# Reciprocal square roots by a power on GpSimd in a two-layer Mamba, DeltaNet and expert kernel

### Which function is being tuned?

```python
def _layernorm(x, axis=-1, eps=1e-05):
    m = jnp.mean(x, axis=axis, keepdims=True)
    v = jnp.var(x, axis=axis, keepdims=True)
    return (x - m) / jnp.sqrt(v + eps)
...
            y = y * jax.nn.silu(z)
            y = y * jax.lax.rsqrt(jnp.mean(y * y, axis=-1, keepdims=True) + EPS) * norm_w
            return jnp.einsum('ble,ed->bld', y, w_out)
```

### What was edited?

The layer norms no longer take a bit shift, a subtraction from a constant and three refinement steps on VectorE. VectorE signals the variance, GpSimd adds epsilon and raises the sum to the power -0.5, and VectorE waits for that before it scales the rows. The root of the y norm goes to GpSimd in the same way, straight from the sum of squares, with epsilon times 512 added and the factor sqrt(512) put into the scaling on VectorE. On GpSimd the root of attn1's norm stands ahead of copy_with_bias(2), and the roots for the experts have the slot that they had on VectorE.

```diff
+            def norm_root(g, blk):
+                s = g % 2
+                pool.wait_ge(*mv_made[g](blk))
+                pool.tensor_tensor(rstd[s][:, :], v3(mv[s], B)[:, :, 1], eps_ln[:, :], ALU.add
+                                   ).then_inc(var_made[g].sem, 1)
+                pool.wait_ge(*var_made[g](blk))
+                pool.tensor_tensor(rstd[s][:, :], rstd[s][:, :], minus_half[:, :], ALU.pow
+                                   ).then_inc(rstd_made[g].sem, 1)
+
+            def start_ffn(g, blk):
+                norm_root(g, blk)
+                copy_with_bias(g, blk)
+
             def attn0(blk):
+                norm_root(0, blk)
...
+                    pool.wait_ge(*ysum_made(blk, r))
+                    pool.tensor_tensor(yst[:, 1:2], yst[:, 0:1], eps_y[:, :], ALU.add).then_inc(yvar_made.sem, 1)
+                    pool.wait_ge(*yvar_made(blk, r))
+                    pool.tensor_tensor(yst[:, 1:2], yst[:, 1:2], minus_half[:, 0:1], ALU.pow
+                                       ).then_inc(yrstd_made.sem, 1)
...
             def attn1(blk):
+                norm_root(2, blk)
                 copy_with_bias(2, blk)
                 for _ in range(len(AHEAD1)):
                     yield
 
             def ffn(y, blk, following, part=ALL):
                 for k in part:
-                    if following and k == FFN_SLOTS.index("norm_rows"):
+                    if following and k == FFN_SLOTS.index("norm_root"):
+                        norm_root(*following)
+                    elif following and k == FFN_SLOTS.index("norm_rows"):
                         copy_with_bias(*following)
                     yield
 
-            walk(pool, attn0, ffn, attn1, copy_with_bias)
+            walk(pool, attn0, ffn, attn1, start_ffn)
...
-            def rsqrt(blk, chain, y, v, tmp):
-
-
-
-                yi, vi = y.bitcast(I32), v.bitcast(I32)
-                chain.step(dve, blk, dve.tensor_scalar(yi, vi, 1, None, ALU.logical_shift_right))
-                chain.step(dve, blk, dve.tensor_scalar(yi, yi, -1.0, float(0x5F3759DF), ALU.mult, ALU.add))
-                for three in (3.0, 12.0, 768.0):
-                    if y.shape[-1] == 1:
-                        chain.step(dve, blk, dve.tensor_scalar(tmp, y, y, v, ALU.mult, ALU.mult))
-                    else:
-                        chain.step(dve, blk, dve.tensor_tensor(tmp, y, y, ALU.mult))
-                        chain.step(dve, blk, dve.tensor_tensor(tmp, tmp, v, ALU.mult))
-                    chain.step(dve, blk, dve.scalar_tensor_tensor(y, tmp, -three, y, ALU.add, ALU.mult))
-
             def norm(g, blk):
                 norm_sums(g, blk)
-                norm_root(g, blk)
                 norm_rows(g, blk)
 
             def norm_sums(g, blk):
-                s, chain = g % 2, dve_n[g]
+                s = g % 2
                 xg = v3(x_in_of[g], B)
                 if g == 0:
                     dve.wait_ge(x_in.sem, blk * 16 + 16)
@@ -915,26 +926,20 @@
                     dve.wait_ge(*x_done[g](blk, B - 1))
                 for r in range(B):
                     last = dve.bn_stats(v3(stats[s], B)[:, r, :], xg[:, r, :])
-                chain.step(dve, blk, last)
+                last.then_inc(dve_n[g].sem, 1)
+                dve.wait_ge(*dve_n[g](blk))
                 carry_wait()
                 for r in range(B):
                     last = dve.bn_aggr(v3(mv[s], B)[:, r, :], v3(stats[s], B)[:, r, :])
-                chain.step(dve, blk, last)
-                chain.step(dve, blk, dve.tensor_scalar(var_e[s][:, :], v3(mv[s], B)[:, :, 1], 1e-05, None, ALU.add))
-
-            def norm_root(g, blk):
-                s, chain = g % 2, dve_n[g]
-                rsqrt(blk, chain, rstd[s][:, :], var_e[s][:, :], rtmp[s][:, :])
-                chain.step(dve, blk, dve.tensor_scalar(rstd[s][:, :], rstd[s][:, :], 1 / RSQRT_SCALE, None,
-                                                       ALU.mult))
+                last.then_inc(mv_made[g].sem, 1)
 
             def norm_rows(g, blk):
-                s, chain = g % 2, dve_n[g]
+                s = g % 2
                 xg = v3(x_in_of[g], B)
+                dve.wait_ge(*rstd_made[g](blk))
                 for r in range(B):
                     dve.tensor_scalar(v3(xn[s], B)[:, r, :], xg[:, r, :], v3(mv[s], B)[:, r, 0:1],
                                       rstd[s][:, r:r + 1], ALU.subtract, ALU.mult).then_inc(xn_made[g].sem, 1)
-                chain.close()
...
-                    dve.wait_ge(*ysum_made(blk, r))
-                    c.step(dve, blk, dve.tensor_scalar(yst[:, 0:1], yst[:, 0:1], 1.0 / DI, 1e-05, ALU.mult, ALU.add))
-                    rsqrt(blk, c, yst[:, 2:3], yst[:, 0:1], yst[:, 1:2])
                     yield
                     dve.wait_ge(*out0_raw(blk, r))
-                    c.step(dve, blk, dve.tensor_scalar(res_a[:, :], A[3][:, 2 * NS:2 * NS + D], yst[:, 2:3],
-                                                       1 / RSQRT_SCALE, ALU.mult, ALU.mult))
+                    dve.wait_ge(*yrstd_made(blk, r))
+                    c.step(dve, blk, dve.tensor_scalar(res_a[:, :], A[3][:, 2 * NS:2 * NS + D], yst[:, 1:2],
+                                                       float(DI) ** 0.5, ALU.mult, ALU.mult))
```

More of the change, by code:

```diff
@@ L51 @@
 COST_LAMBDA = 1e-07
-RSQRT_SCALE = -8192.0
 RING = 8
@@ L161, in program @@
         iota8 = sb("iota8", P, NE)
-        eps_ln = sb("eps_ln", P, 1)
+        minus_half = sb("minus_half", P, B)
+        eps_ln = sb("eps_ln", P, B)
+        eps_y = sb("eps_y", P, 1)
         spare = sb("spare", P, 1)
@@ L176, in program @@
         mv = [sb(f"mv{s}", P, B, 2) for s in range(2)]
-        var_e = [sb(f"var_e{s}", P, B) for s in range(2)]
         rstd = [sb(f"rstd{s}", P, B) for s in range(2)]
-        rtmp = [sb(f"rtmp{s}", P, B) for s in range(2)]
         area_v = sb("area_v", P, 2 * B * (P + CONV - 1))
@@ L286, in program @@
         hT_made = [signal(f"hT{g}_made", B) for g in range(4)]
-        dve_n = [Chain(ctx, nc, f"dve_n{g}", 15) for g in range(4)]
-        dve_a0 = Chain(ctx, nc, "dve_a0", 1 + 1 + 2 * XM + B * 15)
+        dve_n = [signal(f"dve_n{g}", 1) for g in range(4)]
+        mv_made = [signal(f"mv{g}_made", 1) for g in range(4)]
+        var_made = [signal(f"var{g}_made", 1) for g in range(4)]
+        rstd_made = [signal(f"rstd{g}_made", 1) for g in range(4)]
+        dve_a0 = Chain(ctx, nc, "dve_a0", 1 + 1 + 2 * XM + B * 6)
         dt_exp = signal("dt_exp", 1)
@@ L323, in program @@
         ysum_made = signal("ysum_made", B)
+        yvar_made = signal("yvar_made", B)
+        yrstd_made = signal("yrstd_made", B)
         yg_turned = signal("yg_turned", B)
@@ L373, in program @@
         outf_raw = [signal(f"outf_raw{y}", 2) for y in range(2)]
-        res_made = [signal(f"res_made{g}", 1) for g in range(4)]
         def bc(ap, *shape):
@@ L501, in _ @@
             clear(parity[:, :], 0.0)
+            clear(minus_half[:, :], -0.5)
             clear(eps_ln[:, :], 1e-05)
+            clear(eps_y[:, :], DI * 1e-05)
             clear(tails[:, :, :, :])
@@ L1216, in ffn @@
                         norm_sums(*following)
-                    elif slot == "norm_root" and following:
-                        norm_root(*following)
                     elif slot == "norm_rows" and following:
```

### What did one profiled run look like?

How to read it: one execution, slowest core, us unless ns; L and a number is a source line. 1 busy time by engine, 2 the same in 40 slices (tenths; PEclk the granted TensorE clock), 3 DMA queues, 4 the chain that set the end, 5 groups by cost and what they waited for, 6 DMA issues and landing times.

```text
span 2054.8 us, 28928 instructions
## 1 busy us (share of the span) xinstructions
PE 1724.0 (84%) x9828; PEld 1185.2 (58%) x9828; DVE 1289.9 (63%) x3632; ACT 859.4 (42%) x1443; POOL 268.9 (13%) x283
## 2 busy tenths in 40 slices
PE   4776994598998899888998899888998899988868
PEld 3454573455665566655665466655666466656645
DVE  4665674457765767657765767657765677655542
ACT  0323531164443635354443535345443535344422
POOL 1111111002200122002200122002200112000000
PEclk8787997799999999999999899999999999999989
DMA  5010000000000000000000000000000000000000
GB/s 210 1 65 11 0 1 1 11 2 0 1 11 12 1 1 1 11 13 0 1 11 12 1 1 1 11 13 1 1 11 11 2 1 1 1 11 1 1 11 11
DMA packets 11963, 24.04 MB, mean 12 GB/s; under 512 B 2434, under 2 KB 10644, under 8 KB 11028
## 3 DMA queue, kind: packets, MB, share of 16 engines
q1 hardware_dynamic: 11796, 21.97, 2.9%
HBM read 17.78 MB, written 4.19 MB: 11 GB/s over the span
## 4 chain that ended last, share of the span: by engine, by line
PE 68%; DVE 18%; ACT 8%; issue 5%; DMA 0%; SPq 0%; DVEq 0%; ACTq 0%
PE F L1552 13%; PE F L1528 11%; PE A L1306 10%; PE F L1306 3%; PE A L1398 3%; PE F L1571 3%; PE A L1377 3%; PE A L1362 3%; PE A L1453 2%; PE A L1462 2%; PE A L1471 2%; DVE xd L975 2%; ACT hT L642 2%; DVE xs L1053 2%; DVE area_s L975 2%
## 5 line engine op out<-in xcount | busy, mean ns | idle before, releaser
L1552 PEld LDWEIGHTS F<-ffn_w,u_ring 128*128 128x128 f32 x2688 | 341.2, 196 | 115.2 <-issue 68.2
L1552 PE MATMUL F<-ffn_w,u_ring 128*128 128x128 f32 x2688 | 367.0, 283 | 28.0 <-DVE rt L1148 19.4
L1528 PE MATMUL F<-gl,ffn_w 128*128 128x512 f32 x672 | 341.1, 633 | 57.7 <-ACT u_ring L779 44.2
L779 ACT ACTIVATE u_ring<-F,ffn_c 128x512 f32<-128x512 f32 x336 | 224.7, 688 | 204.4 <-PE F L1528 203.0
L1528 PEld LDWEIGHTS F<-gl,ffn_w 128*128 128x128 f32 x672 | 120.4, 200 | 192.0 <-issue 91.4
L1198 DVE SCALAR_TENSOR_TENSOR fo<-F,gates,fo 128x128 f32<-128x128 f32 x448 | 125.8, 343 | 100.8 <-PE F L1552 95.3
L540 POOL TENSOR_TENSOR area_v<-tails,ones 128x12 f32<-128x12 f32 x48 | 16.3, 340 | 735.2 <-ACT hT L642 735.1
L1306 PE MATMUL A<-lin_w,hT 128*128 128x512 f32 (+1 forms) x256 | 90.9, 498 | 23.4 <-DVE yg L1123 18.7
L598 POOL TENSOR_TENSOR x<-gate_bc,out_bias 128x1024 f32<-128x1024 f32 x24 | 62.1, 2586 | 324.2 <-DVE x L943 243.9
L1306 PE MATMUL A<-hT,w_in 128*128 128x512 f32 x192 | 97.1, 639 | 0.0
L1306 PE MATMUL A<-w_in,hT 128*128 128x8 f32 (+1 forms) x256 | 92.1, 491 | 2.5 <-ACT hT L642 2.2
(11 more groups left out here) (254 smaller groups left out, 3301.3 us busy)
## 6 DMA issues: line engine op xcount, KB each, us to landing
ffn_w<-in_ffn_w SPq DMA_DIRECT2D x2, 3208.0 KB, 16.4
x<-in_x SPq DMA_DIRECT2D x8, 512.0 KB, 3.8
out<-x SPq DMA_DIRECT2D x8, 512.0 KB, 3.1
xs<-in_wmod SPq DMA_DIRECT2D x1, 1536.0 KB, 8.6
ffn_w<-in_wmod SPq DMA_DIRECT2D x1, 1536.0 KB, 16.0
w_in<-in_w_in SPq DMA_DIRECT2D x1, 1288.0 KB, 12.2
lin_w<-in_lin_w SPq DMA_DIRECT2D x1, 1056.0 KB, 24.3
w_out<-in_w_out SPq DMA_DIRECT2D x1, 512.0 KB, 12.9
```

What stands on the lines that cost most here:

```text
L779: act.activation(u[j % RING][:, :], F[j % 2][:, :], ACT.Gelu, bias=ffn_c[y][:, col:col + 1]).then_inc(u_made[y].sem, 1)
L1528: pe.matmul(F[j % 2][:, :], w[:, c0:c0 + P], gl[:, :], start=True, stop=True).then_inc(hid_raw[y].sem, 1)
L1552: last = pe.matmul(F[2 + n % 2][:, t], u[j % RING][:, t], w[:, c0:c0 + L], start=(j == js[0]), stop=(j == js[-1] and not shared))
```

### How fast was the old version?

| | before |
|---|---|
| median of three runs | 2065.48 us (2058.15 to 2065.58) |
| the profiled execution | 2056.56 us, span 2054.8 us |
| granted TensorE clock, mean | 0.922 |
| busy: PE, DVE, ACT, POOL | 1724.0, 1289.9, 859.4, 268.9 us |
| share of the span | 84%, 63%, 42%, 13% |
| chain that ended last | PE 68%, DVE 18%, ACT 8%, issue 5% |

### What was predicted before the run?

TensorE was taken to bound most of the kernel, VectorE only short stretches. A gain of 1 to 2 us per block, times 8, plus a few at start and end, made 8 to 20 us: 2052 us forecast, range 2026 to 2075.

### What happened to the run time?

New time over old: 1.0124, so slower.

| | before | after |
|---|---|---|
| median | 2064.94 us | 2088.52 us (2075.38 to 2098.54) |
| ratio | | 1.0124, 95% interval 1.0084 to 1.0164 |
| the profiled execution | 2056.56 us, span 2054.8 us | 2096.41 us, span 2094.7 us |
| granted TensorE clock, mean | 0.922 | 0.912 |
| busy: PE, DVE, POOL | 1724.0, 1289.9, 268.9 us | 1742.4, 1221.8, 349.2 us |

The kernel became 1.2% slower. VectorE lost 704 instructions (3632 to 2928) but only 68 us of busy time, and TensorE, which computes what it computed before, is busy for 18 us more.

A forecast was written before the change was run, and what follows sets the result against it.

The forecast's parts named there:

- VectorE loses about 135 us of work: 64 roots leave VectorE in the row norm of y and the layer norms: about 135 us busy time, 20 us gaps.
- That is worth 8 to 20 us: Little freed VectorE time is on the path: 1 to 2 us per block, times 8, plus a few at start and end.
- A root by GpSimd arrives no later than before: At each norm, an addition and a power on GpSimd, with three tiny operations' time, were estimated at 1 us.
- The copy behind the root of ffn 0 may start ahead of attn1's scan: In attn1, the moved GpSimd copy starts ahead of the decay scan: about 2.5 us in each of 8 blocks, near 2080 us.
- the rival: The slower outcome near 2080 us, from the copy ahead of attn1's scan or a slow power; chance of slower 0.18.
- the power is slow: On GpSimd, one power takes several microseconds and attn1 waits for it: near 2080 us; chance of slower, either way, 0.18.

### Why was the prediction wrong?

The main cause: in the changed kernel GpSimd makes its copy of x for ffn 0 after the root of ffn 0's norm, where before it started as soon as attn1's rows were scaled, and this puts the copy on the decay scan of attn1 and the step behind it, for which TensorE waits. With that copy alone put ahead of its root, all roots still on GpSimd, the kernel took 2063.75 us, a ratio of 0.9999 (0.9978 to 1.0021) to the kernel before, where the change had 1.0124. With only the other copy, the one for attn1, put ahead, it took 2092.46 us and the loss stayed.

- *VectorE loses about 135 us of work.* The size was nearly right: with both copies ahead of their roots VectorE was busy for 118 us less (1289.9 to 1171.9), part of the gain being spent on the scaled rows of three expert norms at the start and the end of the kernel, which copies still hold (34.5 us in all against 22.0).
- *That is worth 8 to 20 us.* This step failed. With the harm taken out, the kernel stood at 0.9983 (0.9962 to 1.0004), at most 8 us and perhaps nothing. The freed time turned into VectorE's own waits: for the projection of y by TensorE (25.2 to 71.0 us), for the roots (0 to 32.8), for expert products (95.3 to 112.3), for the queries and keys (55.2 to 68.9) and for the router's exponentials (36.8 to 49.9), 122 us in these five; in all its idle time rose from 764.9 to 881.5 us. TensorE's busy time stayed (1724.0 and 1723.2 us), and so did its idle time (330.8 and 330.2 us): its waits for the router logits fell from 19.4 to 14.1 us in all, but others rose, as for ScalarE's exponentials ahead of the product with the state (8.0 to 12.6) and for the scaled rows of expert norms (24.4 to 27.0).
- *A root by GpSimd arrives no later than before.* Right at attn1, and VectorE never waited for a root of y. From the first aggregate of attn1's norm to the first scaled row it took 3.0 us before (1029.44 to 1032.45) and 1.8 us after (1042.78 to 1044.57), although addition and power took 0.20 and 1.02 us where 1 us was estimated for both.
- *The copy behind the root of ffn 0 may start ahead of attn1's scan, at about 2.5 us a block, near 2080 us; the chance of any loss was put at 0.18.* This step failed too, and it made the loss: the mechanism was named, but the forecast time had no term for it, its chance and its price were too low, and the top of the stated range, 2075 us, lay under the rival's own 2080. The copy started at 1055.82 us and the scan at 1055.83. The scan took 2.61 us in six of the eight blocks, all but the first and the last, and 0.42 in those two. And two things came on top of the held scan: the second half of the copy held the next step (1.38 us against 0.19), and the idle TensorE lost its clock. TensorE waited 4.10 us in place of 0.80, then the granted clock was 0.50 and the projection of 8 matmuls took 4.96 us in place of 2.85. Summed over the blocks, the trace with only attn1's copy put ahead has 20.4 us more of TensorE's wait and 17.2 us more of its busy time than the trace with both put ahead, which is the whole difference of 37.4 us in their spans.
- *Not foreseen: the copy for attn1 lands on the scaled rows of attn1's own norm.* Four rows took 5.56 us in place of 1.38. TensorE was busy with expert products meanwhile (4.50 of 4.50 us), and the run that left this copy there, and moved only the copy for ffn 0, showed no loss against the kernel before (0.9999).

That the power is slow was no cause: with both copies ahead VectorE still waited 32.8 us for roots, and the time was not above that of before. Nor does the power hold VectorE as the copy does: with only the copy for ffn 0 moved, the scan ran during a power and took 0.42 us. And with all roots on VectorE as before, but the copies held back as in the change, the kernel took 2089.36 us against 2062.96, though there the copies held steps of VectorE's root and the step behind the scan, not the scan itself.

The Trainium skill states, in "SBUF — State Buffer", section "SBUF: two separate sides", that VectorE and GpSimd share a pair of ports under an exclusive lock, kept for a whole instruction by whichever starts first, against VectorE operations with two SBUF inputs (where GpSimd's operation reads SBUF) or in a two-port mode. The trace agrees on the order: with the copy 0.01 us ahead the scan took 2.61 us, and where, in the run with all roots on VectorE and the copies held back, the scan began 0.14 us ahead of the copy, it took 0.42. For a power the measurement differs: the scan that began 0.40 us into a power of 1.02 us took 0.42 too, so a power that started first did not shut it out.

### What carries over to other kernels?

When work is given to an idle engine with a program of its own, look at what stands behind it in that program: a short wait put ahead of a long operation moves the long one to a new place, here right behind the statistics of two norms, where the engine that it blocks has its serial chain. Read from the timeline what the blocked engine does at the new place; where two starts lie as close as here (0.01 and 0.14 us), count with the bad order. VectorE, off the path for most of this kernel, gave back waits when it was freed, not time. And a stall of TensorE is to be priced with the matmuls behind it at the lower clock: here 20.4 us of waits came with 17.2 us of those.

### What did the runs show of the hardware?

- A power on GpSimd took 1.02 us on 128x4 f32 undisturbed, and 0.55 us on 128x1; an addition of 128x4 took 0.20 us.
- During a power on GpSimd VectorE's operations with two SBUF inputs ran as when free: the scan of 128x128 in 0.42 us, and, with all roots on VectorE, products of 128x4 tiles in 0.16 us (2.22 us under a copy).
- A GpSimd copy also held VectorE operations that read one SBUF tile and per-partition scalars: scaled rows of 128x256 (5.56 us for four against 1.38) and ident times a column (1.38 us against 0.19). A reciprocal of 128x128 in the same stretch was not held (0.95 us in both kernels). Which mode each of them ran in no run here shows.
- TensorE, idle for 4.10 us after dense work at a granted clock of 1.00, came back at 0.50 (1.2 GHz) and had that clock from 1060 to 1066 us of the profile. In the run with all roots on VectorE and the copies held back it waited 1.91 us at this place, and the clock fell there too (0.54, then 0.50); in the kernel before it waited 0.80 us, and the clock stayed at 1.00.
